# Stage three of a graph kernel: three of 56 gathered tiles replaced by column copies from a transposed table in SBUF

## The chip, the cores and the metric

The kernel runs on one core of one Trainium2 chip. The metric is the device time of one launch in microseconds, the median of three runs. The profile is of one further execution of the same program.

## The reference, cut to what matters

Three sums over the same 212,500 edges (sorted by `dst`, 12,500 nodes, rows of 128 floats). The first two weight the rows by relation; the third, which the change touches, is plain:

```
feat = relu(z @ W1 + b1);  h = feat * d_invsqrt      # stored in DRAM by stage two
agg  = segment_sum(h[src], dst, num_segments=12500)  # stage three
out  = layernorm(z + ((feat - agg * d_invsqrt) @ W2 + b2))
```

## The kernel before

The edges lie in 1661 tiles of 128 edges. Seven tiles (KG) are a group, eight groups (RING, numbered h = 0 to 7) are a pass of 56 tiles; there are 29 full passes and a shorter one of six groups and 37 tiles (LEFT). Each of the three stages walks all passes.

In stage three (`plain_sum`) GpSimd issues one indirect DMA for each tile (`Gathers.run`, line 532): the 128 rows `h[src]` of a tile land in one slot of `g.rows`, a buffer of 56 slots, so GpSimd may be a whole pass ahead. Before a group it waits until the indices have been copied (`Gathers.take` on ScalarE, line 515) and until the matmuls of the same group of the pass before have read the slots (`summed`). `take(h)` for the next pass itself waits until group h of this pass is summed.

TensorE waits for a group's rows and multiplies each tile with a one-hot matrix `S` (line 832), seven matmuls into one PSUM bank; there are two banks (BUFS). VectorE waits for `summed`, adds the bank to a moving window of `acc` (line 874), and makes the `S` of the group after the next (line 848). Where in `acc` the window starts comes from registers that VectorE loads from `gs_i`, eight with one instruction at the head of a pass, six in the last (line 868). In stages one and two (`relational_sum`) TensorE loads seven registers from `off_i` before each group (line 665), and VectorE loads four of `gs_i` for each half pass (line 736).

After the pass in which the edges of 512 nodes end, `by_chunk` runs `Tail3` for them: ScalarE copies from `acc`, TensorE transposes and multiplies, VectorE normalizes, SyncE stores. There are 25 chunks: 23 have a tail between two passes, the last two a common one at the end. At the head of every chunk each engine loads two registers of `ends_i` (lines 462 and 463). On ScalarE, VectorE and TensorE the order of the program is the order of the work.

Of the kernel before, what the change touches and what calls it, by code (L numbers as in the profile page):

```python
# [79 lines left out]
def build(nc, x, src, dst, rel, w1, sl1, b1, w2, sl2, b2, gw1, gb1, gw2, gb2, out):  # L80
    with ExitStack() as top:
        def sb(name, shape, dt=F32):
            return top.enter_context(nc.sbuf_tensor(name, shape, dt))


        def scratch(name, *shape):
            return nc.dram_tensor(name, shape, F32, kind="Internal").ap()

        tile_lo_d, tile_hi_d = scratch("tile_lo_d", NT), scratch("tile_hi_d", NT)
        x1_d, z_d, feat_d, h_d = (scratch(n, NPAD, D) for n in ("x1_d", "z_d", "feat_d", "h_d"))  # L90


        c = Shared()
        c.W = [sb("w1s", [P, NREL, D]), sb("w2s", [P, NREL, D])]
        c.SL = [sb("sl1s", [P, D]), sb("sl2s", [P, D])]
        c.B = [sb("b1s", [P, 1]), sb("b2s", [P, 1])]
# [8 lines left out]
        c.relf = sb("relf", [P, NT])  # L105
        c.lo_b = sb("lo_b", [P, NT])
        c.glo = sb("glo", [P, NG])
        c.key = sb("key", [P, NT])
        c.gs = sb("gs", [P, NG])
        c.off_i = sb("off_i", [1, NG, KG], I32)  # L110
        c.gs_i = sb("gs_i", [1, NG], I32)
        c.gs8 = sb("gs8", [1, NG])
        c.step_t, c.step_g, c.carry = sb("step_t", [P, 1]), sb("step_g", [P, 1]), sb("carry", [P, 1])
        c.found = sb("found", [NODES, DEG_COLS + COLS])
        c.spread = sb("spread", [NODES, 2 * P - NODES])
        c.deg = sb("deg", [P, NB])
# [6 lines left out]
        c.iota = c.psum[IOTA_BANK][:, 0:TK]  # L123

        loads = [(c.W[0], w1.rearrange("r i o -> i r o")), (c.W[1], w2.rearrange("r i o -> i r o")),
                 (c.SL[0], sl1), (c.SL[1], sl2), (c.GW[0], gw1), (c.GW[1], gw2),
                 (c.B[0], b1.rearrange("(p a) -> p a", a=1)), (c.B[1], b2.rearrange("(p a) -> p a", a=1)),
                 (c.GB[0], gb1.partition_broadcast(P)), (c.GB[1], gb2.partition_broadcast(P))]
        with ExitStack() as ctx:
            c.blocks = Blocks(nc, ctx)  # L130
            prologue = Prologue(nc, ctx, c, (dst, src, rel), loads, tile_lo_d, tile_hi_d)
            tail = Tail1(nc, ctx, c, x, x1_d)
            relational_sum(nc, ctx, c, "r1", x, c.W[0], tail, prologue)
        c.blocks = None
        with ExitStack() as ctx:
            tail = Tail2(nc, ctx, c, x, x1_d, z_d, feat_d, h_d)
            relational_sum(nc, ctx, c, "r2", x1_d, c.W[1], tail, None)
        with ExitStack() as ctx:  # L138
            tail = Tail3(nc, ctx, c, z_d, feat_d, out)
            plain_sum(nc, ctx, c, h_d, tail)  # L140


class Shared:
# [342 lines left out]
class Gathers:  # L486

    def __init__(self, nc, ctx, c, tag, table, which, most):  # L490
        def sem(name):
            return ctx.enter_context(nc.semaphore(f"{tag}_{name}"))

        self.c, self.table, self.which, self.most = c, table, which, most
        self.rows = ctx.enter_context(nc.sbuf_tensor(f"{tag}_rows", [P, UN, D], F32))
# [64 lines left out]
    def wait_rows(self, pe, h, i, tiles):  # L560

        pe.wait_ge(self.landed[h], (i * KG + tiles[h]) * 16)


def relational_sum(nc, ctx, c, tag, table, W, tail, prologue):
# [203 lines left out]
        tail.end_dve(dve)  # L769


def plain_sum(nc, ctx, c, table, tail):


    tag = "r3"
# [5 lines left out]
        return ctx.enter_context(nc.semaphore(f"{tag}_{name}"))  # L781

    most = N // GN + 2
    g = Gathers(nc, ctx, c, tag, table, 1, most)
    summed = g.summed
    S = sb("S", [P, BUFS, KG, GN])

# [5 lines left out]

    @block.sync
    def _(sync):
        tail.sync(sync, rounds_of(sync, c, 1, most))

    @block.scalar
    def _(act):
        g.first(act)  # L800
        zero(act, c, c.acc[:, :]).then_inc(zeroed, 1)
        rounds = rounds_of(act, c, 1, most)
        with act.Fori(0, rounds) as q:
            def iteration(i, tiles):
# [33 lines left out]
    def _(dve):  # L838
# [14 lines left out]
        with dve.Fori(0, rounds) as q:  # L853
# [5 lines left out]
            assert ch.n == per_table  # L859
            for h in range(BUFS):  # L860
                one_hot(h, q, 0)
            dve.wait_ge(zeroed, 1)
            gate(dve, c.passed)

            def iteration(i, tiles):
# [5 lines left out]
                for h in range(len(tiles)):  # L871
# [512 lines left out]
```

## Time and profile before

| | |
|---|---|
| median of 3 runs | 6365.9 us (6364.97 to 6366.16) |
| the profiled execution's own time | 6366.85 us |
| its span, first to last instruction | 6364.8 us |
| stage three in that span | from 4251.2 us to the end |
| gathers | 1661 in each stage |
| granted TensorE clock, mean | 0.641 |

The own time is 2 us over the span, and 0.95 us over the median of the runs. Busy times count only work on data: register operations, waits, branches and the issue of DMAs on other queues than GpSimd's are not busy time, and a gap that they fill is put down to "issue".

### The profile page before, as it was taken

To read this page: it belongs to the slowest core of one execution; us is meant where nothing else is said; L and a number is where in the kernel's file an instruction comes from. 1 tells how busy PE (TensorE), PEld (TensorE's weight loads), DVE (VectorE), ACT (ScalarE), POOL (GpSimd) and SP (SyncE) were. 2 spreads that over 40 slices of the span, in tenths; PEclk is the share of its full clock that TensorE was granted. 3 is DMA by queue.
4 is the path that set the end of the run, shared out by engine and by line. 5 is a ranking of instruction groups with operands and counts; after the bars stand their busy time and mean duration, and the time that the engine had idled before them with its cause. 6 is when DMAs were issued, how large, how long until landed. Compare 5 with 4: busy or idle time off the path is not lost. (4 is left out here: it accounts for less than half of the span.)

```text
span 6364.8 us, 61496 instructions
## 1 busy us (share of the span) xinstructions
PE 3502.2 (55%) x15103; PEld 2704.5 (42%) x15255; DVE 1271.9 (20%) x3102; ACT 554.2 (9%) x1484; POOL 4730.4 (74%) x4994
## 2 busy tenths in 40 slices
PE   3666666666666566566666666643444444344443
PEld 2444444444444444444444444433333334333333
DVE  3222222222222122122222212211111111111111
ACT  1000000000001111011111101110000000000000
POOL 5777777777777677777777777757777777777776
PEclk7777776777777667777766777665555555555555
DMA  3222222222222222222222222212222222222222
GB/s 72 59 59 59 59 56 61 58 59 59 59 59 58 53 69 69 61 71 67 69 69 65 73 61 69 77 52 57 62 62 62 62 57 67 57 62 62 62 62 55
DMA packets 303184, 396.43 MB, mean 62 GB/s; under 512 B 90182, under 2 KB 223286, under 8 KB 303142
## 3 DMA queue, kind: packets, MB, share of 16 engines
q0 software_dynamic: 159456, 326.88, 19.7%
q1 hardware_dynamic: 143686, 69.06, 3.9%
q8 instruction: 18, 0.29, 0.0%
q14 instruction: 24, 0.20, 0.0%
HBM read 363.49 MB, written 32.10 MB: 62 GB/s over the span
## 5 line engine op out<-in xcount | busy, mean ns | idle before, releaser
L532 POOL DMA_INDIRECT r_rows<-h_d,r_idx x1661 | 1585.1, 954 | 541.1 <-issue 505.9
L532 POOL DMA_INDIRECT r_rows<-in_x_dram,r_idx x1661 | 1573.7, 947 | 540.7 <-issue 505.0
L532 POOL DMA_INDIRECT r_rows<-x_d,r_idx x1661 | 1569.9, 945 | 530.2 <-issue 502.8
L680 PE MATMUL bank<-r_S,r_rows 128*128 128x128 f32 x6644 | 1276.9, 368 | 1069.7 <-DMA r_rows<-x_d,r_idx 534.1
L680 PEld LDWEIGHTS bank<-r_S,r_rows 128*128 128x128 f32 x6644 | 1177.0, 273 | 1139.8 <-issue 1126.1
L832 PE MATMUL bank<-r_S,r_rows 128*128 128x64 f32 x3322 | 764.8, 423 | 1140.3 <-DMA r_rows<-h_d,r_idx 1128.4
L832 PEld LDWEIGHTS bank<-r_S,r_rows 128*128 128x128 f32 x3322 | 726.3, 330 | 1181.4 <-issue 1134.8
L714 DVE TENSOR_TENSOR r_S<-bank,key 128x896 f32<-128x896 f32 x476 | 517.0, 1086 | 1016.9 <-PE bank L680 1013.5
L623 ACT COPY r_agg<-bank 128x512 f32<-128x512 f32 x476 | 279.1, 586 | 2971.2 <-PE bank L680 2971.2
L658 PE MATMUL bank<-r_agg,w2s 128*128 128x256 f32 (+1 forms) x960 | 454.7, 642 | 22.7 <-ACT r_agg L623 21.8
L658 PE MATMUL bank<-r_agg,w1s 128*128 128x256 f32 (+1 forms) x960 | 454.4, 641 | 22.5 <-ACT r_agg L623 22.5
L874 DVE TENSOR_TENSOR acc<-acc,bank 128x64 f32 x238 | 52.8, 222 | 1523.5 <-PE bank L832 1449.9
L658 PEld LDWEIGHTS bank<-r_agg,w2s 128*128 128x128 f32 x960 | 233.3, 250 | 205.6 <-issue 198.4
L658 PEld LDWEIGHTS bank<-r_agg,w1s 128*128 128x128 f32 x960 | 230.5, 247 | 208.0 <-issue 194.0
L515 ACT COPY r_idx<-src_i 128x7 int32 x720 | 142.3, 199 | 1730.7 <-PE bank L832 1688.4
L708 DVE TENSOR_TENSOR r_hot_low<-bank,b_low 128x224 bf16<-128x224 f32 x238 | 93.3, 392 | 973.0 <-PE bank L680 969.4
L746 DVE TENSOR_TENSOR acc<-acc,bank 128x64 f32 x476 | 105.7, 222 | 853.4 <-PE bank L658 806.1
L669 PE MATMUL bank<-zeros_bf 128*128 128x512 bf16 x325 | 154.8, 476 | 88.6 <-issue 56.2
L848 DVE TENSOR_TENSOR r_S<-bank,key 128x448 f32<-128x448 f32 x238 | 148.6, 625 | 93.3 <-DVE acc L874 92.7
L669 PEld LDWEIGHTS bank<-zeros_bf 128*128 128x128 bf16 x476 | 54.0, 113 | 251.6 <-issue 212.1
L675 PE MATMUL bank<-r_hot_block,r_hot_low 128*32 128x3 bf16 x1661 | 80.1, 167 | 88.3 <-issue 60.3
L675 PEld LDWEIGHTS bank<-r_hot_block,r_hot_low 128*32 128x32 bf16 x1661 | 58.5, 98 | 107.8 <-issue 107.8
(145 smaller groups left out, 1247.6 us busy)
## 6 DMA issues: line engine op xcount, KB each, us to landing
r_rows<-in_x_dram,r_idx POOLq DMA_INDIRECT x1661, 2.5
r_rows<-x_d,r_idx POOLq DMA_INDIRECT x1661, 2.5
r_rows<-h_d,r_idx POOLq DMA_INDIRECT x1661, 2.5
d_xr<-in_x_dram SPq DMA_DIRECT2D x96, 128.0 KB, 2.3
x_d<-d_yr SPq DMA_DIRECT2D x24, 256.0 KB, 2.4
d_x1r<-x_d SPq DMA_DIRECT2D x48, 128.0 KB
z_d<-d_zr SPq DMA_DIRECT2D x24, 256.0 KB, 2.4
feat_d<-d_fr SPq DMA_DIRECT2D x24, 256.0 KB, 2.4
```

The lines of the kernel that those rows point to most:

```text
L515: act.copy(self.idx[:, h * KG:(h + 1) * KG], self.c.src_i[:, bass.ds(i * UN + h * KG, KG)]).then_inc(self.idx_ready, 1)
L532: pool.indirect_dma_start(out=self.rows[:, s, :], out_offset=None, in_=self.table[:, :], in_offset=bass.IndirectOffsetOnAxis(ap=self.idx[: ...
L623: act.copy(agg[:, h, :, :], agg_ps[h % BUFS][:, :].rearrange("p (n r) -> p n r", r=NREL)).then_inc(agg_out, 1)
L658: mm = pe.matmul(mix_ps[:, 0:groups * GN], W[:, r, :], agg[:, half * MIX:half * MIX + groups, :, r], start=(r == 0), stop=(r == NREL - 1))
L669: pe.matmul(agg_ps[b][:, :], c.zeros_bf[:, :], c.zeros, start=True, stop=False, skip_group_check=True)
L675: mm = pe.matmul(cnt_ps, hot_low[:, b, k, :], hot_block[:, b, k, :], start=(k == 0), stop=(k == tiles[h] - 1))
L680: mm = pe.matmul(agg_ps[b][:, bass.ds(offs[k], TK)], g.rows[:, h * KG + k, :], S[:, b, k, :], start=False, stop=(k == tiles[h] - 1), skip_ ...
L708: dve.tensor_tensor(hot_low[:, b, :, :], c.iota[:, 0:NODES].unsqueeze(1).broadcast_to([P, KG, NODES]), bc_last(c.blocks.low[:, bass.ds(i * ...
L714: dve.tensor_tensor(S[:, b, :, :], c.iota[:, :].unsqueeze(1).broadcast_to([P, KG, TK]), bc_last(c.key[:, bass.ds(i * UN + h * KG, KG)], TK ...
L746: ch.then(dve.tensor_tensor(window, window, mix_ps[:, j * GN:(j + 1) * GN], ALU.add))
L832: mm = pe.matmul(sum_ps[b][:, 0:GN], g.rows[:, h * KG + k, :], S[:, b, k, :], start=(k == 0), stop=(k == tiles[h] - 1))
L848: dve.tensor_tensor(S[:, h % BUFS, :, :], c.iota[:, 0:GN].unsqueeze(1).broadcast_to([P, KG, GN]), bc_last(c.key[:, bass.ds(i * UN + h * KG ...
```

## The change

Stage three first reads the table `h_d` (12,544 rows with the padding) into SBUF, transposes it on TensorE 512 rows at a time, and keeps it as `T`, 128 partitions by 12,544 columns, one column for a node. Weights and other tensors of the first two stages are released to make room.

Three slots of each pass, A (group 2), C (group 4) and B (group 6), are no longer gathered. Instead the tile's 128 node numbers are loaded by a small DMA into one partition, 16 of them at a time into registers (`values_load_multi_w_load_instructions`), and each edge's column of `T` is copied to a column of a 128 by 128 tile. VectorE fills A (128 columns) and 80 columns of B, ScalarE fills C (128 columns) and 48 of B. TensorE transposes the full tile, and ScalarE copies it from PSUM into its slot of `g.rows`. The fills are spread over the groups; VectorE's stand behind its add and one-hot of group h, ScalarE's behind `take(h)`. The shorter last pass has A and C, but not B.

```
-    def __init__(self, nc, ctx, c, tag, table, which, most):
+    def __init__(self, nc, ctx, c, tag, table, which, most, columns=()):
...
                 for s in range(h * KG, h * KG + tiles[h]):
+                    if s in self.columns:
+                        continue
                     pool.indirect_dma_start(
...
+class Columns:
+    A, C, B = 2 * KG + KG - 1, 4 * KG + KG - 1, 6 * KG + KG - 1
+    PARTS_A = {5: (0, 32), 6: (32, 64), 7: (64, 96), 0: (96, 128)}
+    PARTS_B = {1: (0, 20), 2: (20, 40), 3: (40, 60), 4: (60, 80)}
+    PARTS_B_ACT = {3: (80, 104), 4: (104, 128)}
+    PARTS_C = {5: (0, 22), 6: (22, 44), 7: (44, 66), 0: (66, 87), 1: (87, 108), 2: (108, 128)}
+    AT_ONCE = 16
+    BUFFERS = 3
...
+    def load(self, sync):
+        for j, b, n in self.chunks():
+            if j >= self.BUFFERS:
+                sync.wait_ge(self.table_turned, j - self.BUFFERS + 1)
+            sync.dma_start(self.raw[b][:, 0:n, :],
+                           self.table[j * CH:j * CH + n * P, :].rearrange("(a p) f -> p a f", p=P)
+                           ).then_inc(self.raw_in[b], 16)
+    def turn_table(self, pe):
...
+            for a in range(n):
+                mm = pe.transpose(self.banks[b][:, a * P:(a + 1) * P], self.raw[b][:, a, :], self.c.ident[:, :])
...
+    def place(self, act):
...
+            act.copy(self.T[:, j * CH:j * CH + n * P], self.banks[b][:, 0:n * P]).then_inc(self.placed, 1)
...
+    def columns(self, eng, indices, part):
+        since, until = part
+        for e in range(since, until, self.AT_ONCE):
+            n = min(self.AT_ONCE, until - e)
+            _, nodes = self.nc.values_load_multi_w_load_instructions(
+                indices[:, e:e + n], engines=bass.OrderedEngineSet([eng.engine]), min_val=0, max_val=N - 1,
+                skip_runtime_bounds_check_because="edges' nodes, by which the rows are gathered too")
+            for j in range(n):
+                yield e + j, self.T[:, bass.ds(nodes[j], 1)]
+    def fill_a(self, dve, q, i, part):
...
+        for e, column in self.columns(dve, self.ix_a, self.PARTS_A[part]):
+            ins = dve.tensor_tensor(self.a[:, e:e + 1], column, self.c.iota[:, 0:1], ALU.add)
+...
+    def fill_c(self, act, q, i, part):
...
+        for e, column in self.columns(act, self.ix_c, self.PARTS_C[part]):
+            ins = act.copy(self.cc[:, e:e + 1], column)
...
@@ plain_sum, ScalarE @@
         zero(act, c, c.acc[:, :]).then_inc(zeroed, 1)
+        col.place(act)
+        act.wait_ge(col.placed, NCH)
...
+            col.indices_ac(act, q, 0)
+            for part in (5, 6, 7):
+                col.fill_c(act, q, 0, part)
             def iteration(i, tiles):
                 if tiles is FULL:
-                    for h in range(RING):
+                    col.indices_b(act, q, i)
+                for h in range(len(tiles)):
+                    if tiles is FULL:
                         g.take(act, h, q, i + 1)
+                        if h == 4:
+                            act.wait_ge(col.a_filled, col.of_a(q, i) + 1)
+                            col.indices_ac(act, q, i + 1)
+                    if h in (0, 1, 2):
+                        col.fill_c(act, q, i, h)
+                    if tiles is FULL and h in (3, 4):
+                        col.fill_b_act(act, q, i, h)
+                    if tiles is FULL and h in (5, 6, 7):
+                        col.fill_c(act, q, i + 1, h)
+                    if h == 1:
+                        col.evict(act, q, i, 0, g.rows[:, col.A, :])
+                    if h == 3:
+                        col.evict(act, q, i, 1, g.rows[:, col.C, :])
+                    if tiles is FULL and h == 5:
+                        col.evict(act, q, i, 2, g.rows[:, col.B, :])
@@ plain_sum, TensorE @@
         g.start(pe)
+        col.turn_table(pe)
...
                 for h in range(len(tiles)):
+                    if h == 2:
+                        col.turn_a(pe, q, i)
+                    if h == 4:
+                        col.turn_c(pe, q, i)
+                    if tiles is FULL and h == 6:
+                        col.turn_b(pe, q, i)
                     pe.wait_ge(added, n + (h + 1))
                     pe.wait_ge(hot_ready, n + (h + 1))
                     g.wait_rows(pe, h, i, tiles)
+                    if h in (2, 4) or (tiles is FULL and h == 6):
+                        col.wait_evicted(pe, q, i, h // 2 - 1)
@@ plain_sum, VectorE @@
             for h in range(BUFS):
                 one_hot(h, q, 0)
+            dve.wait_ge(col.placed, NCH)
+            for part in (5, 6, 7):
+                col.fill_a(dve, q, 0, part)
...
                     if tiles is FULL or h + BUFS < len(tiles):
                         one_hot((h + BUFS) % RING, q, i + (h + BUFS) // RING)
+                    if h == 0:
+                        col.fill_a(dve, q, i, 0)
+                    if tiles is FULL and 1 <= h <= 4:
+                        col.fill_b(dve, q, i, h)
+                    if tiles is FULL and h >= 5:
+                        col.fill_a(dve, q, i + 1, h)
```

`fill_b` on VectorE is made like `fill_a`, `fill_b_act` on ScalarE like `fill_c`. `indices_ac` issues two DMAs of 512 bytes on ScalarE's queue and `indices_b` one; `turn_*` waits on TensorE until the tile is filled and transposes it, `evict` waits for that transpose, and `wait_evicted` holds the group's matmuls until the slot is written.

## Rows read from the trace of the kernel before

**Rows 1.** The page: busy times, the gathers of stage three

```profile
PE 3502.2 (55%) x15103; PEld 2704.5 (42%) x15255; DVE 1271.9 (20%) x3102; ACT 554.2 (9%) x1484; POOL 4730.4 (74%) x4994
...
L532 POOL DMA_INDIRECT r_rows<-h_d,r_idx x1661 | 1585.1, 954 | 541.1 <-issue 505.9
```

**Rows 2.** The chain that ended last, two passes apart: start us, us, what

```profile
5177.62 1.30 POOL r_rows L532
...
5182.97 1.33 POOL r_rows L532
...
5248.26 1.26 POOL r_rows L532
```

**Rows 3.** Waits in stage three: engine line waited for, us, times, longest

```profile
ACT r_idx L515 <- PE bank L832: 1688.4, 209, 9.2
DVE acc L874 <- PE bank L832: 1449.9, 215, 10.6
```

**Rows 4.** Timeline around a tail: start us, us, operation, [idle before <-releaser]

```profile
5174.26 0.62 DVE L848 TENSOR_TENSOR r_S<-bank,key 128x448 f32<-128x448 f32 x1 [0.39 <-DVE acc L874]
...
5178.16 1.11 PE L931 MATMUL bank<-ident,d_ur 128*128 128x128 f32 x4 [1.79 <-DVE d_ur L1321]
...
5182.55 3.25 PE L832 MATMUL bank<-r_S,r_rows 128*128 128x64 f32 x14 [0.53 <-issue]
5182.79 0.69 DVE L1329 TENSOR_TENSOR d_r<-d_rr,gb2s 128x512 f32<-128x512 f32 x1
...
5184.53 0.38 DVE L1352 BATCH_NORM_AGGREGATE d_mv<-d_st 128x2 f32<-128x6 f32 x4
5185.00 0.30 ACT L1300 ACTIVATE d_sd<-d_mv,eps 128x4 f32<-128x4 f32 x1 [5.11 <-DVEq L1332]
...
5187.13 0.20 ACT L515 COPY r_idx<-src_i 128x7 int32 x1 [1.83 <-issue]
...
5190.07 0.22 DVE L874 TENSOR_TENSOR acc<-acc,bank 128x64 f32 x1 [3.23 <-issue]
5190.72 0.62 DVE L848 TENSOR_TENSOR r_S<-bank,key 128x448 f32<-128x448 f32 x1 [0.43 <-DVE acc L874]
```

**Rows 5.** Instructions that name `gs_i`: duration ns min/median/max, first and last start

```profile
L736 DVEq TENSOR_LOAD <-gs_i x120: 340/351/662, 77.5 to 4211.0; - x120
L868 DVEq TENSOR_LOAD <-gs_i x30: 594/602/834, 4264.7 to 6304.6; - x30
```

**Rows 6.** The same in the short last pass (six registers)

```profile
L868 DVEq TENSOR_LOAD <-gs_i x1: 834/834/834, 6304.6 to 6304.6; - x1
```

**Rows 7.** Line 462, one register each, whole span

```profile
L462 DVEq TENSOR_LOAD <-ends_i x75: 307/317/368, 75.8 to 6303.1; - x75
L462 ACTq TENSOR_LOAD <-ends_i x75: 273/281/288, 78.7 to 6302.4; - x75
L462 PEldq TENSOR_LOAD <-ends_i x75: 299/310/632, 79.4 to 6299.2; - x75
```

**Rows 8.** Line 665, group 4 of a pass: seven registers from offset 28

```profile
L665 PEldq TENSOR_LOAD <-off_i x1: 1061/1061/1061, 3019.2 to 3019.2; - x1
```

**Rows 9.** Line 665, group 5 of that pass: offset 35

```profile
L665 PEldq TENSOR_LOAD <-off_i x1: 1700/1700/1700, 3029.9 to 3029.9; - x1
```

**Rows 10.** Line 665, a group 1 in stage two

```profile
L665 PEldq TENSOR_LOAD <-off_i x1: 2502/2502/2502, 3080.6 to 3080.6; - x1
```

**Rows 11.** Line 463 while the load of rows 10 runs

```profile
L463 DVEq TENSOR_LOAD <-ends_i x1: 522/522/522, 3080.8 to 3080.8; - x1
```

**Rows 12.** `gs_i` (four registers) while the load of rows 10 runs

```profile
L736 DVEq TENSOR_LOAD <-gs_i x1: 583/583/583, 3081.9 to 3081.9; - x1
```

**Rows 13.** Line 874 in stage three, with its register operation

```profile
L874 DVEq FUSED_REGOPS  x238: 46/46/59, 4266.9 to 6346.9; - x119
```

**Rows 14.** Timeline of ScalarE at the head of stage three

```profile
4246.89 1.22 ACT L515 COPY r_idx<-src_i 128x7 int32<-128x7 int32 x8
4251.28 0.88 ACT L509 COPY r_idx<-src_i 128x7 int32<-128x7 int32 x8 [3.18 <-PEq L135]
4252.07 10.69 ACT L373 CAST acc<-zeros_bf 128x12608 f32<-128x12608 bf16 x1
```

**Rows 15.** The page: a load of 128 KB on SyncE, us to landing

```profile
d_xr<-in_x_dram SPq DMA_DIRECT2D x96, 128.0 KB, 2.3
```

**Rows 16.** Timeline at the end of stage three: the last add

```profile
6347.01 0.22 DVE L874 TENSOR_TENSOR acc<-acc,bank 128x64 f32 x1 [0.95 <-PE bank L832]
```

More of the change, by code:

```diff
@@ L93, in build @@
         c = Shared()
-        c.W = [sb("w1s", [P, NREL, D]), sb("w2s", [P, NREL, D])]
-        c.SL = [sb("sl1s", [P, D]), sb("sl2s", [P, D])]
-        c.B = [sb("b1s", [P, 1]), sb("b2s", [P, 1])]
         c.GW = [sb("gw1s", [P, D]), sb("gw2s", [P, D])]
@@ L104, in build @@
         c.node = sb("node", [P, NT])
-        c.relf = sb("relf", [P, NT])
-        c.lo_b = sb("lo_b", [P, NT])
         c.glo = sb("glo", [P, NG])
@@ L109, in build @@
         c.gs = sb("gs", [P, NG])
-        c.off_i = sb("off_i", [1, NG, KG], I32)
         c.gs_i = sb("gs_i", [1, NG], I32)
-        c.gs8 = sb("gs8", [1, NG])
         c.step_t, c.step_g, c.carry = sb("step_t", [P, 1]), sb("step_g", [P, 1]), sb("carry", [P, 1])
-        c.found = sb("found", [NODES, DEG_COLS + COLS])
-        c.spread = sb("spread", [NODES, 2 * P - NODES])
-        c.deg = sb("deg", [P, NB])
         c.dinv = sb("dinv", [P, NB])
@@ L123, in build, with rel_sb @@
         c.iota = c.psum[IOTA_BANK][:, 0:TK]
+        relational = top.enter_context(ExitStack())
+        def rel_sb(name, shape, dt=F32):
+            return relational.enter_context(nc.sbuf_tensor(name, shape, dt))
+        c.W = [rel_sb("w1s", [P, NREL, D]), rel_sb("w2s", [P, NREL, D])]
+        c.SL = [rel_sb("sl1s", [P, D]), rel_sb("sl2s", [P, D])]
+        c.B = [rel_sb("b1s", [P, 1]), rel_sb("b2s", [P, 1])]
+        c.relf = rel_sb("relf", [P, NT])
+        c.lo_b = rel_sb("lo_b", [P, NT])
+        c.off_i = rel_sb("off_i", [1, NG, KG], I32)
+        c.gs8 = rel_sb("gs8", [1, NG])
+        c.found = rel_sb("found", [NODES, DEG_COLS + COLS])
+        c.spread = rel_sb("spread", [NODES, 2 * P - NODES])
+        c.deg = rel_sb("deg", [P, NB])
         loads = [(c.W[0], w1.rearrange("r i o -> i r o")), (c.W[1], w2.rearrange("r i o -> i r o")),
@@ L137, in build @@
             relational_sum(nc, ctx, c, "r2", x1_d, c.W[1], tail, None)
+        relational.close()
         with ExitStack() as ctx:
             tail = Tail3(nc, ctx, c, z_d, feat_d, out)
-            plain_sum(nc, ctx, c, h_d, tail)
+            plain_sum(nc, ctx, c, h_d, src, tail)
 class Shared:
@@ L494, in __init__ @@
         self.c, self.table, self.which, self.most = c, table, which, most
+        self.columns = columns
         self.rows = ctx.enter_context(nc.sbuf_tensor(f"{tag}_rows", [P, UN, D], F32))
@@ L560, in wait_rows @@
     def wait_rows(self, pe, h, i, tiles):
-        pe.wait_ge(self.landed[h], (i * KG + tiles[h]) * 16)
+        per_pass = sum(s not in self.columns for s in range(h * KG, (h + 1) * KG))
+        now = sum(s not in self.columns for s in range(h * KG, h * KG + tiles[h]))
+        pe.wait_ge(self.landed[h], (i * per_pass + now) * 16)
 def relational_sum(nc, ctx, c, tag, table, W, tail, prologue):
@@ L769, in _, with __init__, sb, sem @@
         tail.end_dve(dve)
-def plain_sum(nc, ctx, c, table, tail):
+class Columns:
[6 more added lines that the diff above has]
+    BUFFERS = 3
+    def __init__(self, nc, ctx, c, tag, table, src):
+        def sb(name, shape, dt=F32):
+            return ctx.enter_context(nc.sbuf_tensor(f"{tag}_c{name}", shape, dt))
+        def sem(name):
+            return ctx.enter_context(nc.semaphore(f"{tag}_c{name}"))
+        self.nc, self.c, self.table, self.src = nc, c, table, src
+        self.T = sb("T", [P, NPAD])
+        self.raw = [sb(f"raw{b}", [P, CB, D]) for b in range(self.BUFFERS)]
+        self.a, self.b, self.cc = sb("a", [P, P]), sb("b", [P, P]), sb("c", [P, P])
+        self.ix_a, self.ix_b, self.ix_c = (sb(n, [1, P], I32) for n in ("ix_a", "ix_b", "ix_c"))
+        self.raw_in = [sem(f"raw_in{b}") for b in range(self.BUFFERS)]
+        (self.table_turned, self.placed, self.ac_in, self.b_in, self.a_filled, self.b_filled, self.c_filled,
+         self.turned, self.evicted) = (sem(n) for n in (
+             "table_turned", "placed", "ac_in", "b_in", "a_filled", "b_filled", "c_filled", "turned", "evicted"))
+        self.banks = [c.psum[b] for b in (2, 6, 7)]
+        self.bank = c.psum[2][:, 0:P]
+    def chunks(self):
+        return [(j, j % self.BUFFERS, CB if j < NCH - 1 else LASTB) for j in range(NCH)]
+    def load(self, sync):
[6 more added lines that the diff above has]
+    def turn_table(self, pe):
+        for j, b, n in self.chunks():
+            pe.wait_ge(self.raw_in[b], (j // self.BUFFERS + 1) * 16)
+            if j >= self.BUFFERS:
+                pe.wait_ge(self.placed, j - self.BUFFERS + 1)
+            for a in range(n):
+                mm = pe.transpose(self.banks[b][:, a * P:(a + 1) * P], self.raw[b][:, a, :], self.c.ident[:, :])
+            mm.then_inc(self.table_turned, 1)
+    def place(self, act):
+        for j, b, n in self.chunks():
+            act.wait_ge(self.table_turned, j + 1)
+            act.copy(self.T[:, j * CH:j * CH + n * P], self.banks[b][:, 0:n * P]).then_inc(self.placed, 1)
+    def of_a(self, q, i):
+        return q * (IT + 1) + i
+    def of_b(self, q, i):
+        return q * IT + i
+    def turns(self, q, i, which):
+        return q * (3 * IT + 2) + i * 3 + which
+    def edges_of(self, i, slot):
+        return self.src[bass.ds(i * (UN * P) + slot * P, P)].rearrange("(o e) -> o e", o=1)
+    def indices_ac(self, act, q, i):
+        act.dma_start(self.ix_a[:, :], self.edges_of(i, self.A)).then_inc(self.ac_in, 16)
+        act.dma_start(self.ix_c[:, :], self.edges_of(i, self.C)).then_inc(self.ac_in, 16)
+    def indices_b(self, act, q, i):
+        act.dma_start(self.ix_b[:, :], self.edges_of(i, self.B)).then_inc(self.b_in, 16)
+    def columns(self, eng, indices, part):
[8 more added lines that the diff above has]
+    def fill_a(self, dve, q, i, part):
+        if part == 5:
+            dve.wait_ge(self.ac_in, self.of_a(q, i) * 32 + 32)
+            gate(dve, self.c.passed)
+        for e, column in self.columns(dve, self.ix_a, self.PARTS_A[part]):
+            ins = dve.tensor_tensor(self.a[:, e:e + 1], column, self.c.iota[:, 0:1], ALU.add)
+        if part == 0:
+            ins.then_inc(self.a_filled, 1)
+    def fill_b(self, dve, q, i, part):
+        if part == 1:
+            dve.wait_ge(self.b_in, self.of_b(q, i) * 16 + 16)
+            gate(dve, self.c.passed)
+        for e, column in self.columns(dve, self.ix_b, self.PARTS_B[part]):
+            ins = dve.tensor_tensor(self.b[:, e:e + 1], column, self.c.iota[:, 0:1], ALU.add)
+        if part == 4:
+            ins.then_inc(self.b_filled, 1)
+    def fill_b_act(self, act, q, i, part):
+        if part == 3:
+            act.wait_ge(self.b_in, self.of_b(q, i) * 16 + 16)
+            gate(act, self.c.passed)
+        for e, column in self.columns(act, self.ix_b, self.PARTS_B_ACT[part]):
+            ins = act.copy(self.b[:, e:e + 1], column)
+        if part == 4:
+            ins.then_inc(self.b_filled, 1)
+    def fill_c(self, act, q, i, part):
+        if part == 5:
+            act.wait_ge(self.ac_in, self.of_a(q, i) * 32 + 32)
+            gate(act, self.c.passed)
+        for e, column in self.columns(act, self.ix_c, self.PARTS_C[part]):
+            ins = act.copy(self.cc[:, e:e + 1], column)
+        if part == 2:
+            ins.then_inc(self.c_filled, 1)
+    def turn_a(self, pe, q, i):
+        pe.wait_ge(self.a_filled, self.of_a(q, i) + 1)
+        self.turn(pe, q, i, 0, self.a)
+    def turn_c(self, pe, q, i):
+        pe.wait_ge(self.c_filled, self.of_a(q, i) + 1)
+        self.turn(pe, q, i, 1, self.cc)
+    def turn_b(self, pe, q, i):
+        pe.wait_ge(self.b_filled, self.of_b(q, i) * 2 + 2)
+        self.turn(pe, q, i, 2, self.b)
+    def turn(self, pe, q, i, which, tile):
+        pe.transpose(self.bank, tile[:, :], self.c.ident[:, :]).then_inc(self.turned, 1)
+    def evict(self, act, q, i, which, to):
+        act.wait_ge(self.turned, self.turns(q, i, which) + 1)
+        act.copy(to, self.bank).then_inc(self.evicted, 1)
+    def wait_evicted(self, pe, q, i, which):
+        pe.wait_ge(self.evicted, self.turns(q, i, which) + 1)
@@ L775, in plain_sum @@
+def plain_sum(nc, ctx, c, table, src, tail):
     tag = "r3"
@@ L783, in plain_sum @@
     most = N // GN + 2
-    g = Gathers(nc, ctx, c, tag, table, 1, most)
+    col = Columns(nc, ctx, c, tag, table, src)
+    g = Gathers(nc, ctx, c, tag, table, 1, most, (col.A, col.C, col.B))
     summed = g.summed
@@ L795, in _ @@
     def _(sync):
+        col.load(sync)
         tail.sync(sync, rounds_of(sync, c, 1, most))
```

## The prediction

> **What bounds the kernel now.** I read the page first, then the chain that ended last, the waits, and timelines of stage three. The page gives GpSimd by far the most busy time, and 1661 gathers of 0.95 us in stage three, with 0.3 us of issue before each [rows 1]. The chain is gather after gather: from one pass to the next lie 5248.26 - 5177.62 = 70.6 us for 56 gathers, 1.26 us each [rows 2]. ScalarE and VectorE wait most of the stage for sums that wait for rows [rows 3]. So this stage lasts as long as GpSimd issues; a pass without three gathers would take 70.6 - 3.75 = 66.9 us, and 29 x 3 + 2 = 89 gathers fewer would save 111 us, if the engines that take over the three tiles need less than 66.9 us for a pass. That is the question.
>
> **The new work is mostly register work, which is not busy time.** A fill is, for each 16 columns, one load of registers, then for each column a register operation and a copy.
>
> *Loads.* One register takes 0.32 us on VectorE, 0.28 on ScalarE, 0.31 on TensorE [rows 7]; four take 0.34 to 0.35, eight 0.60 [rows 5], six 0.83 [rows 6]. TensorE's seven take 1.06 us where they start at a multiple of four [rows 8], 1.70 where not [rows 9]. One reading fits all: a load is a row of accesses, the first about 0.3 us and each further one 0.23 to 0.25; an access brings four registers from a start that is a multiple of four, and one otherwise. Six are then 4+1+1, eight 4+4, seven 4+1+1+1 or seven singles (0.31 + 6 x 0.232). On VectorE, where every start is a multiple of four, 16 take 0.35 + 3 x 0.25 = 1.10 us, and 4 take 0.35. On ScalarE 16, 8, 6 and 4 take 1.03, 0.53, 0.78 and 0.28; but parts 6, 0 and 1 of C start at 22, 66 and 87: there 16 take 0.28 + 15 x 0.232 = 3.76 us, the remaining six 1.44 and five 1.21.
>
> The Trainium skill (Runtime: NRT & Kernel Launch, Instruction fetch mechanics) puts such a load at about 200 ns a register even in bulk. VectorE's eight in 0.60 us disagree [rows 5], the seven in 1.70 us come near it [rows 9]. By it VectorE's 208 columns would need 41.6 us of loads a pass in place of 14.6, and the time of the kernel would come out some 29 x 27 = 780 us higher.
>
> *Columns.* None is in the trace. Small operations back to back are the lower bound: 0.38/4 = 0.095 us on VectorE [rows 4], 0.88/8 = 0.11 on ScalarE; with two waits and two register operations each it is 1.22/8 = 0.15 [rows 14]. One register operation is 0.046 us [rows 13]. I take 0.12 on both engines, bounds 0.095 and 0.15. VectorE's columns read one operand from SBUF and one from PSUM, as the one-hots do; gathers grow to 1.33 us beside L1329, which reads two from SBUF [rows 2, 4], so I cost GpSimd nothing for them.
>
> *VectorE alone.* A part of 32 columns: 2 x 1.10 + 32 x 0.12 = 6.04 us; one of 20: 1.10 + 0.35 + 2.40 = 3.85. Four of each are 39.6 us, of which loads 14.6. Add and one-hot take 5190.07 to 5191.34, with the gap 1.35 us a group, 10.8 a pass; from the end of the last one-hot, 5174.88, to the next add a tail takes 15.2 [rows 4]. Together 65.6 us: just below 66.9.
>
> *ScalarE's parts.* Parts 0 and 1: 3.76 + 1.21 + 21 x 0.12 = 7.49 us; part 2: 3.71; each of B's two: 1.03 + 0.53 + 24 x 0.12 = 4.44; parts 5 and 7: 4.45; part 6: 7.84.
>
> *The chain of a pass.* The engines wait for each other: a group's matmuls for the evicted tile, ScalarE's next `take` and VectorE's next add for those matmuls. I take 0.3 us for a `take` or an `evict`, 3.35 for a group's matmuls with the signal [rows 4].
> 1. ScalarE: loop head 1.85 [rows 4], takes 0 and 1, parts 0 and 1, evict A: 17.7; matmuls of group 2: 21.1.
> 2. take 2, part 2, take 3, B's first part, evict C: 9.05; matmuls of group 4: 33.5.
> 3. take 4, two index DMAs about 1.0, B's second part, take 5, part 5, evict B: 10.8; matmuls of group 6: 47.6. VectorE keeps up: its B part after the sum of group 4 ends at 38.7, part 5 of A at 46.
> 4. VectorE: groups 6 and 7, 2 x (1.35 + 6.04): 62.4.
> 5. Tail, from the issue of the last one-hot, near 5174.4, to the end of ScalarE's last operation, 5185.30: 10.9 [rows 4]. 73.3 us.
>
> Without a tail ScalarE ends its parts 6 and 7 at 60.5 and saves most of the loop head: about 59.5. With 23 and 6 passes the mean is 70.4, before anything collides.
>
> *Collisions.* Both engines load registers much of the time. When two of VectorE's loads fell into one of TensorE's, it took 2.50 us for 1.70 [rows 9, 10], 0.4 more for each, and they took 0.52 for 0.32 [rows 7, 11] and 0.58 for 0.34 [rows 5, 12]. In steps 1 to 3 ScalarE loads 16.2 of 47.6 us and VectorE makes 36 accesses: 12.3 meet, 4.9 us. In step 4 16 accesses meet ScalarE's 7.0 of 14.8 us: 7.6 x 0.24 = 1.8. So a pass takes 70.4 + 6.7 = 77.1 us; none colliding gives 70.4, all colliding 70.4 + 36 x 0.4 + 16 x 0.24 = 88.6.
>
> *Start.* ScalarE clears `acc` until 4262.8 [rows 14]. For the table, a buffer's round is a load (2.3 us landing for 128 KB [rows 15], the nearest row, issue 0.5), four transposes 1.1 [rows 4], signals 0.3: 4.2 us for three chunks in turn, 25 x 1.4 = 35 us, to 4287 (between 17 us, ScalarE's copies alone, and twice as much). Index DMAs 3.3 and VectorE's three parts 18.1: 4308. GpSimd gathers its first pass meanwhile, until 4318.
>
> *Sum.* 4308 + 29 x 77.1 = 6544; the short pass has steps 1 and 2, some collisions and group 5: 41; from the last add to the end 6364.8 - 6347.0 = 17.8 [rows 16]. Span 6603 us, 238 more than before. The own time, 6366.85, is 2 us over its span and 0.95 over the median, so the median should be near **6604 us**. In words: gathers that GpSimd no longer issues come back as waits for ScalarE and VectorE, which become the bound.
>
> **Rivals.**
> - *Odd starts cost ScalarE nothing (other side).* Place: the loads at 22, 66 and 87. Parts 0 and 1 become 1.03 + 0.53 + 2.52 = 4.08, step 1 6.8 us shorter, collisions 4.2; the mean is 67.8, all but GpSimd's 66.9. Sum about 6322 us. It decides below a mean of about 69. For it: no row of ScalarE shows more than one register. Against: TensorE's loads split by the start in every pass.
> - *Loads are hidden or wide:* 16 registers in 0.35 us. VectorE needs 56 us, GpSimd stays the bound: 6366 - 111 = 6254 us. It decides where loads and collisions on the chain fall from 27 to 16 us a pass. Against: eight cost 0.25 more than four [rows 5].
> - *Every register singly on VectorE too:* 16 take 3.8 us, a part of 32 columns 11.4; step 2 grows to 20 us, step 3 to 22, step 4 to 25.5, the mean to 96, with collisions about 105: 4308 + 29 x 105 + 59 = 7412 us. Against: four in 0.34 us [rows 5]. The Trainium skill's rule on loads (the section named above) is of this kind.
> - *Standstill:* few collisions and columns near 0.11, the chain at about 70 us: 6366 us.
>
> **How the numbers follow.** Forecast 0.69, singles 0.04, odd starts free 0.12, hidden loads 0.08, standstill 0.07. A measurement of this kernel tells some 0.2% (13 us) from no change. Faster: 0.20 (of the first two of the other side); same: 0.07; slower: 0.73. The forecast's own range: no collisions 6405, all 6950; columns at 0.095 us take 196 x 0.025 = 4.9 us from a pass (-142), at 0.15 add 5.9 (+170). With 8 in 10 inside, 6320 to 6880: it reaches to the odd starts and leaves out hidden loads, singles and the worst of the collisions.
>
> **What would show it.** 1572 gathers in stage three; GpSimd waiting some 10 us a pass for ScalarE's index copies (now 541.1 - 505.9 = 35 us in all [rows 1]); loads of 16 near 1.1 us on VectorE and near 3.8 on ScalarE at odd starts, longer where they meet; columns 0.12 us apart; passes of 80 us with a tail and 66 without. Wrong would be: 66.9 us between passes with GpSimd never waiting (loads or columns cheaper than I take them), or VectorE's loads near 4 us.

## The result, and the profile after

| | before | after |
|---|---|---|
| median | 6365.9 us | 6385.1 us (12 runs, 6382.3 to 6387.0) |
| ratio | | 1.003, 95% interval 1.0021 to 1.0039 |
| span of the profiled execution | 6364.8 us | 6382.6 us |
| gathers in stage three | 1661 | 1572 |

Slower by 19 us, 0.3%. The direction is the one forecast, the size is not: the forecast was 238 us.

The page after, its lines on busy time, instruction fetches and gathers (compare [rows 1]):

```profile
PE 3547.4 (56%) x15290; PEld 2729.2 (43%) x15442; DVE 2016.8 (32%) x9262; ACT 1121.9 (18%) x6830; POOL 4638.0 (73%) x4905
...
q14 instruction: 341, 2.79, 0.1%
...
L541 POOL DMA_INDIRECT r_rows<-h_d,r_idx x1572 | 1492.6, 949 | 617.2 <-issue 514.1
```

GpSimd is idle longer than before (617.2 us against 541.1 [rows 1]) although it has 89 gathers fewer to issue. The chain that ended last is no longer gathers ([rows 2]); its line on engines names TensorE, ScalarE and VectorE, and GpSimd not at all:

```profile
issue 8%; ACTq 8%; PE 6%; ACT 5%; DVE 4%; DVEq 1%; DMA 0%
```

Here is that chain over one pass with a tail (start, us, what; "ACTq" and "DVEq" are register loads and other work of those engines' sequencers; "issue" is time in which the engine waited for nothing shown):

```profile
5017.48 3.48 ACTq L865
...
5024.58 3.24 ACTq L865
...
5031.07 0.27 ACT r_rows L927
5031.38 3.26 PE bank L1027 x14
...
5043.04 3.26 PE bank L1027 x14
...
5056.61 3.26 PE bank L1027 x14
5059.99 0.23 DVE acc L1072
...
5066.86 0.23 DVE acc L1072
...
5074.19 0.63 ACT d_aT L1498
...
5084.74 3.08 issue
...
5090.52 3.47 ACTq L865
```

These are the forecast's steps 1 to 5, in its order: two long loads of ScalarE, the eviction of A, the matmuls of groups 2, 4 and 6, VectorE's groups 6 and 7, the tail. Over the 18 passes that both follow and precede a tail the steps last, in the mean and worked out from these marks in each pass, 22.9, 11.7, 13.6, 14.0 and 10.9 us (forecast 21.1, 12.4, 14.1, 14.8 and 10.9): 73.0 us against a sum of 73.3. What the forecast put on top, 6.7 us a pass for register loads that collide, isn't there. The register loads of line 865 (duration ns min/median/max, first and last start), all of ScalarE's and VectorE's between 4330 and 6340 us, and then single ones of ScalarE in parts 3, 6, 0 and 4 (0 and 4 stand behind index DMAs that ScalarE has just issued):

```profile
L865 ACTq TENSOR_LOAD <-r_cix_c x346: 313/1038/4122, 4329.0 to 6339.9; - x173
L865 ACTq TENSOR_LOAD <-r_cix_b x116: 537/780/1310, 4338.5 to 6315.6; - x116
...
L865 DVEq TENSOR_LOAD <-r_cix_b x232: 343/724/1112, 4329.1 to 6315.3; - x116
L865 DVEq TENSOR_LOAD <-r_cix_a x230: 1095/1100/1125, 4351.7 to 6336.1; - x115
...
L865 ACTq TENSOR_LOAD <-r_cix_b x1: 1011/1011/1011, 5111.9 to 5111.9; - x1
L865 ACTq TENSOR_LOAD <-r_cix_c x1: 3422/3422/3422, 5133.1 to 5133.1; - x1
L865 ACTq TENSOR_LOAD <-r_cix_c x1: 3654/3654/3654, 5090.3 to 5090.3; - x1
L865 ACTq TENSOR_LOAD <-r_cix_b x1: 1295/1295/1295, 5120.6 to 5120.6; - x1
```

VectorE's 230 loads of 16 registers for tile A lie between 1.095 and 1.125 us. Nearly three quarters of them (170) meet a load of ScalarE, and they are no longer for it: 1.100 us at the median, 1.098 for the others. ScalarE's one of 4.12 us stands beside a tail's store, of which more below.

### The profile page after: what moved, and what is told of

Read it like the earlier page. It is cut to its first block and busy times, and to the rows that moved or that the text cites. A ratio compares the mean times of both kernels' runs of the same rounds, so it can differ in the third digit from the quotient of the medians.

```text
span 6382.6 us, 86470 instructions
## 1 busy us (share of the span) xinstructions
PE 3547.4 (56%) x15290; PEld 2729.2 (43%) x15442; DVE 2016.8 (32%) x9262; ACT 1121.9 (18%) x6830; POOL 4638.0 (73%) x4905
## 5 line engine op out<-in xcount | busy, mean ns | idle before, releaser
L541 POOL DMA_INDIRECT r_rows<-h_d,r_idx x1572 | 1492.6, 949 | 617.2 <-issue 514.1
L1027 PE MATMUL bank<-r_S,r_rows 128*128 128x64 f32 x3322 | 739.6, 423 | 385.8 <-ACT r_rows L927 356.9
L877 DVE TENSOR_TENSOR r_ca<-r_cT,bank 128x1 f32<-128x1 f32 x3840 | 464.1, 156 | 288.1 <-issue 288.1
L905 ACT COPY r_cc<-r_cT 128x1 f32 x3840 | 394.3, 187 | 566.7 <-issue 566.7
L757 DVE TENSOR_TENSOR acc<-acc,bank 128x64 f32 x476 | 105.7, 222 | 852.6 <-PE bank L669 805.3
L886 DVE TENSOR_TENSOR r_cb<-r_cT,bank 128x1 f32<-128x1 f32 x2320 | 281.9, 156 | 130.8 <-issue 130.8
L923 PE MATMUL bank<-ident,r_ca 128*128 128x128 f32 x30 | 14.3, 476 | 359.0 <-DVE r_ca L877 359.0
L1135 PE MATMUL bank<-ident,d_aT 128*128 128x128 f32 x98 | 27.2, 433 | 277.5 <-ACT d_aT L1498 277.5
```

Source lines behind the costliest of these rows:

```text
L541: pool.indirect_dma_start(out=self.rows[:, s, :], out_offset=None, in_=self.table[:, :], in_offset=bass.IndirectOffsetOnAxis(ap=self.idx[: ...
L877: ins = dve.tensor_tensor(self.a[:, e:e + 1], column, self.c.iota[:, 0:1], ALU.add)
L886: ins = dve.tensor_tensor(self.b[:, e:e + 1], column, self.c.iota[:, 0:1], ALU.add)
L905: ins = act.copy(self.cc[:, e:e + 1], column)
```

## The experiments

Theory 1: the forecast's chain is right, and register loads of two engines side by side cost nothing. Theory 2, the forecast's own: they cost 0.2 to 0.4 us where they meet, and something else was taken too dear and hides it.

**All starts of C multiples of four.**

```
-    PARTS_C = {5: (0, 22), 6: (22, 44), 7: (44, 66), 0: (66, 87), 1: (87, 108), 2: (108, 128)}
+    PARTS_C = {5: (0, 24), 6: (24, 48), 7: (48, 68), 0: (68, 88), 1: (88, 108), 2: (108, 128)}
```

> Edit: the parts of C begin at 0, 24, 48, 68, 88 and 108, all multiples of four; nothing else is changed. Theory 1 (the chain of a pass as I worked it out, with register loads of two engines side by side costing nothing): ScalarE's loads of 16 take 1.02 us in every part in place of 3.43 in parts 6, 0 and 1, those of 4 take 0.3. Parts 0 and 1 lie on the chain, so a pass loses 2 x (3.43 + 1.12 - 1.03 - 0.30 + 0.09) = 6.6 us: 66 us with a tail, 53 without, mean 63.6. That is below GpSimd's 66.9, so GpSimd becomes the bound again: the pass loses 70.25 - 66.9 = 3.3 us, 29 x 3.3 = 97 us in all, time about 6288 us, at the least 6254 (GpSimd never waiting). Theory 2 (VectorE's loads and columns set the pass, ScalarE's are hidden): the loads shorten, the time stays within 10 us of 6385.

6268.0 us, ratio to before 0.9844 (0.9831 to 0.9858): faster than both kernels, by 98 us than the one before. ScalarE's loads of C:

```profile
L865 ACTq TENSOR_LOAD <-r_cix_c x324: 307/782/1276, 4403.8 to 6188.0; - x162
```

No load of C is longer than 1.28 us. So starts that are no multiples of four cost the change 6385.1 - 6268.0 = 117 us. Step 1, up to the end of group 2's matmuls, fell by 4.1 us and not by 6.6: behind ScalarE's shorter parts VectorE's part 0 of A is next, and TensorE waits for it before it transposes A. Between loads of `gs_i` a pass takes 68.7 us with a tail and 54.7 without, 65.8 in the mean (72.6, 58.9 and 69.8 in the changed kernel), and GpSimd's waits behind 4330 us almost vanish (here the changed kernel, then this one):

```profile
POOL r_rows L541 <- issue: 496.1, 1472, 9.2
POOL r_rows L541 <- ACT r_idx L522: 63.6, 38, 7.8
```

```profile
POOL r_rows L541 <- issue: 447.7, 1468, 0.6
POOL r_rows L541 <- ACT r_idx L522: 12.2, 40, 0.3
```

The time is 20 us under the 6288 that was expected, and GpSimd is not the bound that the expectation had: it issues without waiting, 1.254 us apart in the mean (66.4 us for 53), but its last gather ends at 6222 us and the last add begins at 6249, and the chain that ended last still lies on the other three engines.

**Two column tiles, B gathered again.**

```
-    g = Gathers(nc, ctx, c, tag, table, 1, most, (col.A, col.C, col.B))
+    g = Gathers(nc, ctx, c, tag, table, 1, most, (col.A, col.C))
...
-                if tiles is FULL:
-                    col.indices_b(act, q, i)
...
-                        col.fill_b_act(act, q, i, h)
...
-                        col.fill_b(dve, q, i, h)
```

The eviction and the transpose of B go with them.

> Edit: tile B is gathered again (54 gathers a full pass); A and C stay column tiles, with C's odd starts. Theory 1: without B's parts ScalarE has some 10 us less in steps 2 and 3 and VectorE 16 us less in all, the chain falls well below GpSimd's 54 x 1.26 = 68.1 us, and GpSimd is the bound: 60 gathers fewer than before the change, time 6366 - 75 = 6291 us, up to 6310 with waits. On the loop's jump: if the long stall there (2.9 us on VectorE, 2.4 to 2.9 on ScalarE, 0.2 before the change) comes from the length of the loop's code, it is gone or much shorter here, with some 170 instructions fewer on VectorE and 100 on ScalarE; if it belongs to the jump itself, it stays at 2.5 to 2.9 us. On the 3.65 us of ScalarE's load in part 0, for 3.43 elsewhere: if it comes from the index DMA of B issued just before, it falls to 3.43 here; if from VectorE's loads beside it, it stays 3.65. Theory 2 (two column tiles still cost what the collisions cost): 6360 us or more.

6291.7 us, ratio 0.988 (0.9865 to 0.9896), as theory 1 says: GpSimd is the bound (its last gather ends 3.7 us before the last add, as in the kernel before). The long jump at the loop's end is gone on ScalarE and stays on VectorE (below). Part 0's load is 3.43 to 3.48 us where no tail precedes it, and 3.8 to 4.1 behind a tail, which neither theory had. Such a load, and what SyncE issues at that time:

```profile
L865 ACTq TENSOR_LOAD <-r_cix_c x1: 3932/3932/3932, 4425.5 to 4425.5; - x1
```

```profile
4425.12 0.99 SPq L1454 DMA_DIRECT2D out_dram<-d_o  x2
```

It runs beside a store of the tail's output out of SBUF, as do all 23 of these loads behind a tail.

**The table alone.** It is read and transposed, all 56 tiles are gathered.

```
-    g = Gathers(nc, ctx, c, tag, table, 1, most, (col.A, col.C, col.B))
+    g = Gathers(nc, ctx, c, tag, table, 1, most)
```

and the calls of `fill_*`, `indices_*`, `turn_a` to `turn_c`, `evict` and `wait_evicted` left out.

> Edit: the table is read, transposed and kept in SBUF as in the changed kernel, and VectorE waits for it, but all 56 tiles are gathered and no column is copied. It tells the price of the start alone. Theory 1: hidden, because GpSimd gathers its first pass until 4322 us whatever the others do and the sums begin at some 4298: 6366 us within 6. Theory 2: the 35 us in which no sum is made are paid in full: 6400 us.

6364.8 us, ratio 0.9997 (0.9988 to 1.0006). The first sum came at 4299.8 us in place of 4267.0, and GpSimd's first pass hid it. The start costs nothing where GpSimd is the bound.

**One register for 16 columns on VectorE.**

```
+            m = 1 if eng is self.nc.vector else n
             _, nodes = self.nc.values_load_multi_w_load_instructions(
-                indices[:, e:e + n], engines=bass.OrderedEngineSet([eng.engine]), min_val=0, max_val=N - 1,
+                indices[:, e:e + m], engines=bass.OrderedEngineSet([eng.engine]), min_val=0, max_val=N - 1,
...
-                yield e + j, self.T[:, bass.ds(nodes[j], 1)]
+                yield e + j, self.T[:, bass.ds(nodes[j % m], 1)]
```

> Edit: VectorE loads one register for each 16 columns and uses it for all of them, so 15 of 16 of its columns are those of another node (tiles A and B of the sum are other numbers); instructions per column are unchanged. VectorE's load takes 0.32 us in place of 1.10, with one access in place of four. Theory 1 (loads side by side cost nothing): ScalarE's loads stay at 1.02, 0.76, 1.12, 3.43 and 3.65 us; the pass loses only the four loads of step 4, 4 x 0.78 = 3.1 us, to 67.1, GpSimd's bound: about 6295 us. Theory 2 (meetings cost ScalarE 0.2 to 0.4 us per access met and something else I took too dear hides that): ScalarE's loads fall, those of 16 by 0.5 us and more, and the time falls to GpSimd's floor, 6260 to 6280 us.

One run: 6328.7 us, span 6326.9. ScalarE's loads are as in the changed kernel, with a quarter of VectorE's accesses beside them:

```profile
L866 ACTq TENSOR_LOAD <-r_cix_c x314: 312/1040/3645, 4407.4 to 6196.4; - x157
L866 DVEq TENSOR_LOAD <-r_cix_a x210: 299/306/327, 4405.3 to 6192.8; - x105
```

That speaks for theory 1, but the time was to be 6295. With one register for all, VectorE also needs only one register operation for 16 columns, which the expectation had denied; its columns come 0.07 us apart, and it is far ahead. What then ends step 4 is ScalarE's parts 6 and 7, whose last copies lie just ahead of the tail's first:

```profile
4425.87 0.65 ACT L906 COPY r_cc<-r_cT 128x1 f32 x6 [0.68 <-issue]
4426.70 0.62 ACT L1499 COPY d_aT<-acc 128x512 f32 x1 [0.18 <-issue]
```

So in step 4 the two engines are close to each other, which a sum along VectorE alone had not shown. From the add of group 2 to the next pass's, passes with a tail go from 72.9 to 70.6 us, 2.4 in place of the 3.1 that was expected, and those without stay (57.5 and 57.7): there ScalarE's parts had been the last already. 23 x 2.4 = 55 us is nearly all of the 56 us that were gained.

**VectorE's loads at odd starts.**

```
-            _, nodes = self.nc.values_load_multi_w_load_instructions(
-                indices[:, e:e + n], ...
+            nodes = []
+            for a, b in ((e, e + 1), (e + 1, e + n)) if eng is self.nc.vector else ((e, e + n),):
+                nodes += self.nc.values_load_multi_w_load_instructions(
+                    indices[:, a:b], ...
```

> Edit: VectorE loads each 16 registers as one and then fifteen from an odd start, in place of four accesses of four. Theory 1 (a load is a row of accesses, four registers from a multiple of four and one otherwise, and loads of two engines side by side cost nothing): the pair takes 0.32 + 0.32 + 14 x 0.23 = 3.9 us in place of 1.10, for fours 0.32 + 0.78 = 1.1 in place of 0.34; VectorE has 12 x 2.8 + 4 x 0.76 = 37 us more a pass and sets it: about 52 + 37 = 89 us without a tail and 102 with one, time 6385 + 29 x 30 + 17 = 7270 us; and ScalarE's loads, which now meet VectorE's most of the time, stay at 1.02 and 3.43. Theory 2 (each access that meets another engine's load costs 0.2 to 0.4 us): ScalarE's loads of 16 rise by 1 us and more, VectorE's fifteen rise above 4.5, and the time goes above 7500 us.

One run: 7218.7 us, near theory 1's 7270.

```profile
L867 DVEq TENSOR_LOAD <-r_cix_a x425: 309/3393/3421, 4399.9 to 6995.3; - x142
L867 ACTq TENSOR_LOAD <-r_cix_c x316: 312/1115/3656, 4399.6 to 6999.1; - x158
```

Fifteen registers from an odd start take 3.39 us on VectorE, 0.22 for each behind the first, and 16 from a multiple of four 1.10: the start decides on this engine too. ScalarE's loads now meet loads of 3.4 us and stay what they were, 3.66 us at the most in this window.

**TensorE loads too.**

```
...
+                    _, regs = nc.values_load_multi_w_load_instructions(
+                        c.src_i[0:1, 1:8], engines=bass.OrderedEngineSet([pe.engine]), min_val=0, max_val=N - 1, ...
+                    for r in regs:
+                        pe.matmul(c.psum[2][:, 256:257], c.ident[:, :], col.T[:, bass.ds(r, 1)], start=True, stop=True)
```

> Edit: TensorE loads seven registers (from an odd start, of a tile that is only read) before each group of stage three and multiplies one column for each, into a corner of a bank that nobody reads. It tells whether the price of 0.4 us that I took from TensorE's loads in stages one and two belongs to TensorE. Alone such a load took 1.70 us there. Theory 1 (TensorE's loads and another engine's hold each other up, ScalarE's and VectorE's don't): TensorE's loads take 1.70 us alone and 2.1 to 2.5 where they meet, and ScalarE's and VectorE's that meet them rise by 0.2 us and more (VectorE's 1.10 and ScalarE's 1.02 to 1.3 and above). Theory 2 (in stage three no pair costs anything): all stay at 1.70, 1.10, 1.02, 3.43. The time rises by what of 8 x 3 us a pass isn't hidden: 6500 to 7000 us by either.

One run: 6471.9 us, a little under the 6500 to 7000 expected: most of the loads are hidden, and in a pass between two tails only step 2 is longer, by some 2 us.

```profile
L1017 PEldq TENSOR_LOAD <-src_i x232: 1696/1700/2014, 4341.3 to 6420.7; - x116
```

Of 238 loads in stage three 137 meet another engine's and no store: all take 1.70 to 1.72 us. Those longer than 1.9 are 21 of the 23 beside a tail's store. So it isn't TensorE either. With this in view I sorted the trace of before: of line 665's 476 loads 453 have no store issued in the 2.2 us ahead of them or during them, and all of these take 1.06 to 1.08 or 1.70 to 1.73 us, among them 28 that meet another engine's load, and 47 beside one of SyncE's loads into SBUF; of the other 23, 22 take 2.4 us or more. The load of [rows 10], from which the price came, began at 3080.6. SyncE in the trace of before, just then:

```profile
3079.37 0.40 SPq L1097 DMA_DIRECT2D feat_d<-d_fr  x1
3080.19 0.37 SPq L1101 DMA_DIRECT2D h_d<-d_hr  x1
```

**Stores beside the loads**, to test just that.

```
         col.load(sync)
+        sync.wait_ge(col.placed, NCH)
+        for k in range(48):
+            if k >= 2:
+                sync.wait_ge(kept[k % 2], 16 * (k // 2))
+            sync.dma_start(spare[k * P:(k + 1) * P, :], col.T[:, 0:CH]).then_inc(kept[k % 2], 16)
...
```

> Edit: once the table is in SBUF, SyncE also stores 48 blocks of 256 KB of it to spare DRAM, two at a time, beside the first passes of stage three, before it turns to the tails; work is added, none left out. In the traces so far every load of registers that took longer than its kind lay beside a store out of SBUF or behind a DMA that its own engine had just issued, and loads that only met another engine's loads did not. Theory 1 (the 0.4 us that I charged for a meeting of two loads is the price of a store's reads beside a load): in the 100 us or so of the stores ScalarE's loads of 16 take 1.2 us and more for 1.02, those at odd starts 3.8 to 4.3 for 3.43, and VectorE's rise too; after the last store they are back at 1.02, 3.43 and 1.10. Theory 2 (the longer loads came from something else at a chunk's end): all stay as in the changed kernel. The time itself may rise by 0 to 60 us, for the gathers beside the stores.

One run: 6393.8 us. The loads from 4300 to 4360 us, while the stores run, and from 4370 to 4800, when they are over:

```profile
L865 ACTq TENSOR_LOAD <-r_cix_c x13: 317/1636/5229, 4298.6 to 4360.0; - x13
L865 DVEq TENSOR_LOAD <-r_cix_a x9: 1101/1530/1640, 4298.7 to 4359.2; - x9
...
L865 ACTq TENSOR_LOAD <-r_cix_c x76: 312/1078/3636, 4367.6 to 4785.7; - x76
...
L865 DVEq TENSOR_LOAD <-r_cix_a x51: 1095/1099/1117, 4371.3 to 4786.6; - x51
```

VectorE's 1.10 becomes 1.53 at the median, ScalarE's 3.43 up to 5.23, and both are back afterwards. A store out of SBUF makes a register load longer; another load alone doesn't. Nearly all loads beside a store also meet another engine's load, so whether a meeting adds to the price of a store isn't separated; but it isn't needed, since of the eight beside a store that met none, in this run and the one before, four are longer all the same (1.97 and 1.95 us for 1.70 on TensorE, 0.84 for 0.76 and 0.91 for 0.54 on ScalarE).

**The index DMA of B behind part 0.**

```
-                if tiles is FULL:
-                    col.indices_b(act, q, i)
                 for h in range(len(tiles)):
...
                         col.fill_c(act, q, i, h)
+                    if tiles is FULL and h == 0:
+                        col.indices_b(act, q, i)
```

> Edit: ScalarE issues the index DMA of B behind part 0 of C, in place of ahead of take 0. Theory 1 (a load that stands right behind a DMA issue of its own engine takes 0.2 to 0.3 us longer): part 0's load of 16 falls from 3.65 to 3.43 us and part 1's rises from 3.43 to 3.65; part 4's of B, behind the other two index DMAs, stays at 1.30. Theory 2 (VectorE's load of gs_i beside it makes part 0's longer): part 0 stays at 3.65 and part 1 at 3.43. The time stays within 10 us of 6385 by either.

One run: 6387.6 us. Part 0's load and part 1's, in one pass:

```profile
L865 ACTq TENSOR_LOAD <-r_cix_c x1: 3433/3433/3433, 5147.7 to 5147.7; - x1
L865 ACTq TENSOR_LOAD <-r_cix_c x1: 3640/3640/3640, 5155.2 to 5155.2; - x1
```

The 0.2 us moved with the DMA: theory 1.

## Why the size was wrong

**The term that failed is the collisions**, "+6.7 us a pass", taken from [rows 10 to 12]. The longer loads there did overlap two others, but so did both with the stores of a tail. Loads in the middle of a pass have no store beside them, so the term is 0 there, but for 0.2 and 0.3 us on the two loads of ScalarE behind its own index DMAs. It is 6.7 x 29 = 194 us of the 220 us by which the span was missed. The forecast named "no collisions" as an end of its range, 6405 us; the time lies 20 us under that, and next to the rival "standstill" (few collisions, a chain of about 70 us, 6366 us), which had a chance of 0.07.

**The direction** came out right, but by the start and not by the passes. From the first load of `gs_i` to the last 29 passes take 2039.9 us before [rows 5] and 2023.3 after (the line below): the passes became 0.6 us shorter each, -17 us in all. But the first of them begins 55 us later, 4320.1 for 4264.7, because the engines first place the table and fill the first columns; and what lies behind the last such load got 21 us shorter (39.2 for 60.2). With GpSimd as the bound the same table cost nothing (the run with the table alone); with a chain on the other engines as the bound the late start is paid. That a shorter start would give this time back was not tried.

The other terms, against the span of 6603 us that was forecast:
- *Passes:* from VectorE's first load of `gs_i` to the last (the line below) lie 29 passes of 69.8 us, forecast 77.1, and 70.4 without collisions: -213 us, 18 of them not from collisions.
- *Start:* VectorE begins the first pass at 4318.3, not 4308: +10. ScalarE's 25 copies of the table come 1.36 us apart, near the forecast's 1.4, but begin only after the clearing of `acc`, at 4262.9; with three buffers only three chunks can be transposed ahead of them, and my 4287 had let all run since 4252.
- *Short pass and end:* 41 us in place of 59: -18. It was costed as if ScalarE had its takes and all its parts there.

```profile
L1066 DVEq TENSOR_LOAD <-gs_i x30: 595/605/1109, 4320.1 to 6343.4; - x30
```

That the five steps sum up to 73.0 us, as forecast, is partly luck: inside it errors cancel. What was taken too dear: ScalarE's columns come 0.093 us apart ((1.58 - 0.19)/15 from the line below), not 0.12, which takes some 3.6 us from the 132 columns of steps 1 to 3; its loads at odd starts take 3.43 and 1.12, not 3.76 and 1.21, 0.21 for a register. VectorE's columns are 0.118 apart, as forecast.

```profile
5094.11 1.58 ACT L905 COPY r_cc<-r_cT 128x1 f32 x16 [3.59 <-issue]
```

```profile
5134.93 1.92 DVE L877 TENSOR_TENSOR r_ca<-r_cT,bank 128x1 f32<-128x1 f32 x16 [0.62 <-issue]
```

What was missed: **the jump back in the loop.** The branch and the instruction behind it, behind a pass without a tail: first VectorE before the change (0.2 us between them), then ScalarE and VectorE after it (2.4 and 2.8), then VectorE and ScalarE in the kernel with two column tiles (2.7 and 0.2):

```profile
L465 DVEq COMPARE_BRANCH  x1: 63/63/63, 5104.4 to 5104.4; - x1
L465 DVEq FUSED_REGOPS  x1: 74/74/74, 5104.7 to 5104.7; - x1
```

```profile
L471 ACTq COMPARE_BRANCH  x1: 50/50/50, 5144.4 to 5144.4; - x1
L471 ACTq FUSED_REGOPS  x1: 59/59/59, 5146.8 to 5146.8; - x1
...
L471 DVEq COMPARE_BRANCH  x1: 74/74/74, 5147.0 to 5147.0; - x1
L471 DVEq FUSED_REGOPS  x1: 74/74/74, 5149.9 to 5149.9; - x1
```

```profile
L471 DVEq COMPARE_BRANCH  x1: 74/74/74, 5079.7 to 5079.7; - x1
L471 DVEq FUSED_REGOPS  x1: 74/74/74, 5082.5 to 5082.5; - x1
...
L471 ACTq COMPARE_BRANCH  x1: 50/50/50, 5076.5 to 5076.5; - x1
L471 ACTq FUSED_REGOPS  x1: 156/156/156, 5076.8 to 5076.8; - x1
```

The trace records, from one such branch to the next, 68 instructions of VectorE and 34 of ScalarE before, 504 and 422 after, 334 and 315 with two tiles; and the page counts 341 small instruction fetches after where it had 24, and 178 with two tiles. So the stall comes with the length of the loop: 2.7 us a pass, up to 78 us in all, which the forecast hadn't. ScalarE's loop head, 1.85 us in the forecast, took 5.40 up to take 0 in the pass that begins at 5084.92:

```profile
5090.32 0.20 ACT L522 COPY r_idx<-src_i 128x7 int32 x1 [5.40 <-issue]
```

The Trainium skill (Runtime: NRT & Kernel Launch, Instruction fetch mechanics) says that a taken branch to a target outside the two pages of 256 instructions that an engine holds makes it fetch before it goes on. The traces agree: in the changed kernel each of the 27 jumps back of VectorE's and of ScalarE's two loops lasts 2.4 to 3.7 us, and in each an instruction fetch (queue q14) begins 0.7 to 2.1 us behind the branch; with two tiles ScalarE's 27 last 0.22 us and have none. The number of recorded instructions alone doesn't set it: VectorE stalls with 334, and with 312 in the run with one register, ScalarE not with 315; where a loop lies in its pages the traces don't show.

Point by point of what was to show it: 1572 gathers, yes. GpSimd waits 617.2 - 1572 x 0.305 - 35 at the start = 103 us for others, 3.5 a pass and not 10 (0.305 is 505.9/1661 [rows 1]). Loads of 16 at 1.10 us on VectorE and 3.4 at odd starts on ScalarE, yes; longer where they meet, no. Passes of 72.6 and 58.9 us, forecast 80 and 66. The rival "odd starts cost nothing" is out, and so are "hidden or wide" and "every register singly": the model of a load as accesses of four or of one held on ScalarE, VectorE and TensorE.

## What to carry to other kernels

Before a price is taken from two rows that overlap, list everything else that overlaps them, the DMAs of idle engines first, and look for a pair that overlaps without the suspect. When instructions by the hundred go into a loop, look at the jump: compare the gap behind the branch with the gap in a short loop. Loads of several registers should start at multiples of four.

## What the hardware showed that I hadn't expected

- A register load beside a store out of SBUF: 1.53 us for 1.10 (VectorE), up to 5.23 for 3.43 (ScalarE); beside other engines' loads alone no change.
- A register load right behind a DMA issue of its own engine: 3.64 us for 3.43, 1.30 for 1.02.
- The jump of a loop: 0.2 us with 315 recorded instructions on ScalarE, 2.4 with 422, and a fetch inside each long one.
- Within the long loops three columns of VectorE and two of ScalarE a pass stand 0.47 and 0.37 us apart in place of 0.12 and 0.09. Behind 140 of these 146 gaps in the changed kernel a fetch begins 0.85 to 1.6 us after the column ahead of the gap (behind a random moment in one case of ten), so they go with fetches; no run took the fetches away to see the gaps go.
